# Cross-attention of a perceiver layer: value products moved ahead of scores in a group, and one copy of keys moved up in VectorE's program

**Profile.** One profiled execution on the slowest core, in us unless ns is written; L12 is line 12 of the kernel. 1 busy time (PEld: TensorE's weight loads), 2 busy tenths in 40 slices (PEclk: granted clock), 3 DMA queues, 4 the chain that ended last, 5 costly groups with the idle time before them and its releaser, 6 DMA issues.

```text
span 1204.2 us, 32635 instructions
## 1 busy us (share of the span) xinstructions
PE 1184.5 (98%) x12300; PEld 942.9 (78%) x12300; DVE 752.1 (62%) x1833; ACT 623.7 (52%) x1232; POOL 600.5 (50%) x331
## 2 busy tenths in 40 slices
PE   7999999999999999999999999999999998999997
PEld 6877777777777777777777777898888887888886
DVE  4256656756756666666666665458877899527323
ACT  6456556656656666566566557642232346433431
POOL 6922342532532523424424329467766663665763
PEclk9999999999999999999999999999999999999999
DMA  8145555555555555455455454201000113343431
GB/s 290 30 137 138 151 140 142 137 139 150 125 139 151 129 134 155 126 139 150 129 146 139 129 144 112 75 6 26 22 20 20 24 33 106 123 151 111 158 120 54
DMA packets 89314, 137.01 MB, mean 114 GB/s; under 512 B 20768, under 2 KB 25120, under 8 KB 89248
## 3 DMA queue, kind: packets, MB, share of 16 engines
q1 hardware_dynamic: 82208, 124.01, 36.7%
q10 hardware_dynamic: 5760, 7.87, 2.8%
q0 software_dynamic: 1280, 4.20, 1.0%
HBM read 63.39 MB, written 6.29 MB: 58 GB/s over the span
## 4 chain that ended last, share of the span: by engine, by line
PE 93%; DVE 3%; issue 1%; POOL 1%; DMA 1%; ACT 0%; SPq 0%; POOLq 0%; DVEq 0%
PE psum L220 44%; PE psum L1856 7%; PE psum L2174 7%; PE psum L1137 7%; PE psum L238 6%; PE psum L249 5%; PE psum L294 4%; PE psum L1165 3%; PE psum L1126 3%; PE psum L875 3%; PE psum L1178 1%; PE psum L1221 1%; DMA tok<-in_x 1%; PE psum L280 1%; PE psum L1158 1%
## 5 line engine op out<-in xcount | busy, mean ns | idle before, releaser
L418 DVE CUSTOM_DVE_ANT_0 prob<-psum,mbias 128x512 f32<-128x512 f32 x256 | 165.4, 684 | 202.6 <-PE psum L238 202.6
L336 ACT ACTIVATE prob<-prob,nmx 128x512 f32<-128x512 f32 x256 | 182.7, 715 | 102.1 <-DVE nmx L418 77.4
L342 ACT ACTIVATE prob<-prob,rinv 128x512 f32<-128x512 f32 x256 | 176.3, 712 | 0.0
L596 POOL TENSOR_SCALAR ctx_a<-ctx_r 128x1536 fp32r<-128x1536 f32 x16 | 65.5, 4095 | 216.5 <-DMA ctx_r<-in_ctx 196.4
L441 DVE STREAM_TRANSPOSE blocks<-prob 128x512 f32<-128x512 f32 x240 | 163.1, 699 | 12.6 <-ACT prob L342 12.6
L596 POOL TENSOR_SCALAR ctx_b<-ctx_r 128x1536 fp32r<-128x1536 f32 x16 | 65.5, 4092 | 186.5 <-PE psum L220 159.1
L367 ACT ACTIVATE V<-psum 128x512 f32<-128x512 f32 x120 | 71.7, 598 | 166.1 <-PE psum L220 166.1
L220 PE MATMUL psum<-ctx_b,wk_h 128*128 128x512 f32 x384 | 127.2, 398 | 0.0
L220 PE MATMUL psum<-ctx_a,wk_h 128*128 128x512 f32 x384 | 126.7, 398 | 0.0
L220 PE MATMUL psum<-wv_h,ctx_b 128*128 128x512 f32 x384 | 124.8, 391 | 0.2 <-DVE K L433 0.2
L220 PE MATMUL psum<-wv_h,ctx_a 128*128 128x512 f32 x384 | 124.2, 390 | 0.3 <-DVE K L433 0.3
(11 more groups left out here) (242 smaller groups left out, 2838.4 us busy)
## 6 DMA issues: line engine op xcount, KB each, us to landing
turned<-blocks SPq DMA_DIRECT2D x840, 64.0 KB
ctx_r<-in_ctx SPq DMA_DIRECT2D x32, 768.0 KB
w_r<-in_L_ffn_W SPq DMA_DIRECT2D x64, 256.0 KB, 2.8
turned<-blocks ACTq DMA_DIRECT2D x120, 64.0 KB
xres<-in_x SPq DMA_DIRECT2D x16, 256.0 KB
out<-tok SPq DMA_DIRECT2D x16, 256.0 KB, 2.0
pX<-squares SPq DMA_DIRECT2D x52, 64.0 KB, 2.0
tok<-in_x SPq DMA_DIRECT2D x3, 1024.0 KB, 12.0
```

Of the source, the lines that this page charges most:

```text
L336: act.activation(prob[:, r, :], prob[:, r, :], ACT.Exp, bias=nmx[:, r:r + 1], scale=-1.0, accum_out=rsum[:, r:r + 1]).then_inc(s_ex, 1)
L342: act.activation(prob[:, r, :], prob[:, r, :], ACT.Copy, scale=rinv[:, r:r + 1]).then_inc(s_pn, 1)
L418: dve.tensor_tensor_reduce(prob[:, r, :], S_bank[r], mbias[:, b, :], 1.0, 3.0e38, ALU.add, ALU.min, nmx[:, r:r + 1]).then_inc(s_mx, 1)
L596: pool.tensor_scalar(y[:, 0], ctx_r[:], 1.0, None, ALU.mult).then_inc(s_cx, 1)
```

**Timings so far.**

| | before |
|---|---|
| time, median of 3 | 1207.1 us |
| the profiled execution's own time | 1205.95 us |
| span of the profile | 1204.2 us |
| TensorE matmul busy | 1184.5 us (98%) |
| VectorE busy | 752.1 us (62%) |
| ScalarE busy | 623.7 us (52%) |
| TensorE in the chain that ended last | 93%, L220 44%, L238 6%, L249 5% |
| granted TensorE clock, mean | 0.998 |

**Computes.**

```python
# x: 32 x 64 x 512, context: 32 x 512 x 384, 16 heads of 32, float32
q = (x @ Wq).reshape(B, N, HEADS, hd).transpose(0, 2, 1, 3)
k = (context @ Wk).reshape(B, M, HEADS, hd).transpose(0, 2, 1, 3)
v = (context @ Wv).reshape(B, M, HEADS, hd).transpose(0, 2, 1, 3)
scores = jnp.einsum('bhid,bhjd->bhij', q, k) * scale
attn = softmax(where(mask, scores, -max), axis=-1)
out = jnp.einsum('bhij,bhjd->bhid', attn, v)
return out.transpose(0, 2, 1, 3).reshape(B, N, DIM) @ Wo
```

**Modification.** TensorE issues a group's value products before its scores, not behind them. VectorE copies item 0 before it subtracts the outputs and transposes the first block, not behind them. The place of the copy of item 1 is as it was. The groups of the last tile are as they were.

```diff
         def pe_group(pe, g, q, first=False):
-            pe_scores(pe, g, q, first)
             if not (first and q < 2):
                 pe_exchanged_values(pe, g, q, first)
+            pe_scores(pe, g, q, first)
             pe_item(pe, g, q, 0)
             pe_item(pe, g, q, 1)
             if q == 1 and not first:
@@
             dve_inverse(dve, g, q, 0)
             dve_max(dve, g, q, 3)
             dve_inverse(dve, g, q, 1)
+            dve_item(dve, g, q, 0)
             if not (first and q < 2):
                 dve_outputs(dve, g, q, 2)
             dve_blocks(dve, g, q, 0, first)
-            dve_item(dve, g, q, 0)
             dve_inverse(dve, g, q, 2)
             dve_blocks(dve, g, q, 1)
             dve_inverse(dve, g, q, 3)
```

**Effect.** The edit cost 1.2% of the run time.

The changed kernel takes 1221.8 us (median of 4 runs, 1221.01 to 1222.69) against 1207.08 us before (4 runs, 1205.65 to 1207.3): ratio 1.0124, 95% interval 1.0111 to 1.0137, so it is slower by 1.2%, some 15 us. The span of the profile went from 1204.2 to 1219.2 us, at the same granted TensorE clock, 0.998.

What follows compares the result with a forecast made beforehand. It took TensorE to bound the kernel, with no wait in a group. Standstill of 43 x 0.4 = 17 us, less 2 us for closer value products, gave 1222 us, between 1208 and 1231.

Steps and rivals of the forecast that it cites:

- The cause: VectorE's second copy of keys, not moved, ends at about 409.3 instead of 408.26, so TensorE stands still before item 3.
- The size of the slip: Scores, and all VectorE and ScalarE work hanging on them, come about 1.03 us later in the group.
- The standstill: TensorE stands still before item 3 about 0.4 us in each of some 43 groups, 17 us; groups with q = 1 escape.
- The two microseconds taken off: Value products may start a little closer behind the items than scores do: 2 us less in all.
- The exchange: Value products need exchanged blocks 1 us earlier, issued 1 us later; longer groups give that room back: nothing added.
- The way to the other side: VectorE's first maximum sooner, cheaper tile-shape switches: second copy in time, 60 groups save 0.1 us each, 1201 us; faster: chance 0.14.
- The first copy: On VectorE, moving it up past the subtraction and one transposition gives back what it loses, about 1.03 us.

**Why the prediction was right.**

It forecast 1222 us, slower, and 1221.8 was measured. The mechanism was right; that the number fits to 0.2 us is partly luck, as two of its terms missed by some 4 us each and cancelled. The main cause of the loss is TensorE's wait for VectorE's second copy of keys, 13.2 us of the 15. Item 3, which waits for that copy, is the last of the four runs of nine matmuls that fill a group behind its scores and value products, and item 2 is the one ahead of it. The steps one by one:

- **The cause.** It said that the second copy of keys, which was not moved, would slip by as much as the scores and let TensorE stand in front of item 3. That is the cause of the loss. With that copy also moved up one place the kernel took 1208.6 us and not 1221.8, though TensorE's new order was kept; and with TensorE's old order and that copy one place later the kernel took 1226.3 us, though nothing was swapped. The swap of value products and scores costs little by itself: 0.03 us in a group where both copies are in time, and 2.1 us in the whole kernel (1208.6 us against 1206.5, with the small waits for exchanged blocks in it).
- **The size of the slip.** It took 1.03 us, the slot of the value products, for the delay of everything that hangs on the scores. VectorE's first maximum starts 1.57 us behind the scores' start in both kernels, and the scores start 1.03 us into the group (407.67 to 408.70). The copy was forecast to end about 8.5 us into the group, and ended at 8.48.
- **The standstill.** It forecast about 0.4 us in each of some 43 groups, 17 us. Some 44 groups waited. Those with q = 0 and 2 grew by 0.40 us, those with q = 3 by 0.26 us only, because there VectorE starts its first maximum 1.46 us behind the scores (419.53 to 420.99) and not 1.57. In the program only the even groups wait there for a new mask too; that this is what makes the 0.11 us was not tried. A full tile lost 1.09 us where 3 x 0.4 would be 1.2, and 0.11 us of the 1.09 stays when both copies are in time. What hangs on the second copy is 0.98 us in a tile, 13.7 us in 14 tiles, and 13.2 us by the times of the two kernels: the term of 17 us was some 4 us too large.
- **What the 0.4 us is made of.** The second matmul of item 3 came 8.87 us into the group (416.54 less 407.67), and 8.56 us into it in the kernel with both copies moved up, which stood nowhere: 0.31 us is standstill. The other 0.09 us is pace. Behind the scores, and again behind the standstill, some six matmuls follow each other at 0.23 to 0.24 us and not at 0.227: from the first matmul behind the scores to the eighth it took 1.72 us (409.75 to 411.47), against 1.69 behind the value products before (402.90 to 404.59). The prediction had the 0.4 us right for these groups and this part not in it: its 0.4 us was all standstill.
- **The two microseconds taken off.** It took 2 us off because value products might start a little closer behind the items than scores do. They do not: 0.31 us from the last matmul of an item to the value products (407.36 to 407.67), 0.32 us before, to the scores (410.94 to 411.26). This step failed: the swap cost 2.1 us where 2 us were to be saved. That this error of some 4 us and the one of the standstill, of the same size and the other way, left 1222 us standing is luck.
- **The exchange.** It added nothing for value products that need their blocks 1 us sooner while these leave 1 us later. One such wait of TensorE, 0.9 us, is in the trace of the changed kernel, about 110 us into it, where the second tile starts. In the first tile two weight loads waited for blocks, 0.5 and 0.4 us, where they stand idle 0.35 us in any case, and after 110 us none waits: the 0.26 to 0.40 us that the groups with q = 0, 2 and 3 grew by fit with the room that the exchange was said to get. With both copies moved up the groups are short again and the waits are two, 1.2 us together.
- **The way to the other side.** As its strongest rival it named a first maximum that would come sooner once no value products ran into the scores' tail, and cheaper switches of tile shape, for 1201 us. Neither is there: 1.57 us before and after, and 2.08 us for the two stages in either order.
- **The first copy.** It said that moving this copy, the one that item 2 waits for, gives back what it loses. It does: the copy ended 5.86 us into the group (413.53 less 407.67), against 5.92 before, and item 2 did not wait. Unmoved it would have cost more than the second: with TensorE's order changed alone the kernel took 1244.2 us, and the matmuls of item 2 stood idle 0.56 us for that copy, in groups that grew by up to 0.9 us. The prediction compared the copy's end with the start of item 2's first matmul; its weights load earlier, at 406.86, only 0.12 us behind the copy's end at 406.74, so nearly the whole slip reaches TensorE. The move bought back 22 of those 38 us; of the other 15, 13.2 hung on the second copy.

The Trainium skill, Perfetto Trace Analysis, section Optimization Strategy, says that one gap repeating through a stretch on the engine that should be saturated can mean that there is too little SBUF or PSUM for the next tile. The trace agrees, with 44 such gaps: four items share two banks, so each item of values waits until the item of keys two places before it has been copied out. The gaps went with no bank added, when both copies were moved up. The same page, section Matmuls, asks that matmul groups rotate through PSUM banks so that copying one out overlaps the next. The rotation is in this kernel before and after, and what decided was how much of the overlap was left over: in the kernel before, the second copy ended at 408.26, some 0.6 us before the weights of item 3, and the first, at 406.74, 0.12 us before those of item 2. Those weight loads, in the trace of the kernel before (the second of the two at 408.67, which starts at about 408.89, is item 3's):

```profile
406.86 0.19 PEld L220 LDWEIGHTS psum<-wv_h,ctx_b 128*128 128x128 f32 x1
...
408.67 0.41 PEld L220 LDWEIGHTS psum<-wv_h,ctx_b 128*128 128x128 f32 x2
```

**What to carry to other kernels.**

When a stage is put ahead of another on a saturated engine, its own length is neither won nor lost (here the two stages took 2.08 us in either order); what it delays is all that other engines do for the stage it displaced. List the copies among that work that free a buffer, and compare for each its margin to its reader with the delay: here 1.03 us of delay met margins of 0.1 and 0.6 us, so both copies had to move and only one was moved. Moving a copy up past an independent operation of the same engine, once its input is there, cost nothing here (the first copy moved alone: 1205.2 us against 1206.5), and it was worth more than the change around it: 13.2 us for the second copy, 22 us for the first once TensorE's order was swapped.

**What the runs showed of the hardware.**

- The wait for a freed bank is met by the weight load first, and the load starts 0.05 to 0.06 us behind the recorded end of the copy in all three kernels looked at (416.15 to 416.20 in the changed kernel, 401.22 to 401.28 with TensorE's order changed alone, 419.21 to 419.27 with the old order and the second copy later). An undisturbed load starts with the matmul before its own, some 0.23 us ahead, and that lead takes up part of the wait: 0.46 us at the load of 416.20 reached the matmuls as 0.31 us. The Trainium skill, TensorE: Matmul & The Clock Gate, section "Architectural detail: the array is 16× 32×32, not 1× 128×128", says that TensorE's queue can pull weight loads ahead of matmuls that are under way; the trace agrees, as the load of 415.55 in the changed kernel shows, beside the matmul of the same time.
- The change to the small tile shapes cost the same in either order. The Trainium skill, TensorEngine Tiling (Array Packing), section Key Properties, says that a change of tiling mode drains TensorE. The trace fits: the first small-tile matmul starts 0.31 to 0.32 us behind the last full one, where full ones follow each other at 0.227 us, and behind the two small stages the second full matmul starts 0.33 us after the first, before and after (402.90 to 403.23, 409.75 to 410.08). How much of this is a drain, the runs do not separate. The 0.81 us for which weight loads stand idle behind the scores is another thing: the sixteen loads of the scores take 0.23 us together, and their matmuls a slot of 1.05 us.
- Matmuls behind scores or behind a standstill of 0.3 us run at 0.23 to 0.24 us apart for about six of them, at a granted clock of 1.00 in both stretches of the changed kernel (409.75 to 411.50, 416.20 to 418.20). What holds them is open.
